# A state-space scan: output written over its gates, ScalarE's products placed between its decays, delta*u in two buffers

## The edit

- The product of result and gate is written over the gate tile `sz`; the ring `yz` is gone, and each channel block has its own semaphore of stores. In SyncE's program the store of the last chunk's result comes first in a step; the next gates are loaded in steps 4 to 7, after the store of that block.
- `du` has two buffers. GpSimd makes the next chunk's delta\*u after its product with C in steps 6, 7, 9 and 10, instead of 9, 10, 11 and 12.
- The turning of the rows of B moves from step 13 to the end of step 11; the four turnings of delta\*u move from steps 14 and 15 (two in each) to the second slice of steps 12, 13, 14 and 15.
- ScalarE's four products of a transposed tile stand one behind each of the four decays of a step, instead of all behind the fourth; the copy of the state stands behind the first decay.
- At the start, the rows of B are loaded ahead of the inputs.

```diff
+    DU_AT = {6: 0, 7: 1, 9: 2, 10: 3}
...
-        du = m.sb("s2_du", [P, ND, TC])
+        du = [m.sb(f"s2_du{i}", [P, ND, TC]) for i in range(2)]
-        yz = [m.sb(f"s2_yz{i}", [P, TC]) for i in range(2)]
...
-                    sp.dma_start(D["yz"][d * P:(d + 1) * P, c * TC:(c + 1) * TC], yz[n % 2][:]).then_inc(yz_out[n % 2], 16)
+                    sp.dma_start(D["yz"][d * P:(d + 1) * P, c * TC:(c + 1) * TC], sz[:, d, :]).then_inc(yz_out[d], 16)
...
+                load_rows(0)
                 for d in range(ND):
                     load_inputs(0, d)
-                load_rows(0)
...
+                    if g == 0 and c:
+                        store(c - 1, d)
+                    if g == 1 and c:
+                        sp.wait_ge(yz_out[d], 16 * c)
+                        load_gate(c, d)
                     if g == 0 and c + 1 < NC:
                         sp.wait_ge(d_done, c * ND + d + 1)
                         load_inputs(c + 1, d)
...
-                    if g == 0 and c:
-                        store(c - 1, d)
-                        load_gate(c, d)
...
-                    if c:
-                        pool.wait_ge(turned, c * NTAKE)
-                        pool.wait_ge(du_copied, sum(T < c * Q for T in DVE_AT))
+                    if c >= 2:
+                        pool.wait_ge(turned, (c - 1) * NTAKE)
+                        pool.wait_ge(du_copied, sum(T < (c - 1) * Q for T in DVE_AT))
...
-                    if 9 <= q < 9 + ND and c + 1 < NC:
-                        delta_u(c + 1, q - 9)
+                    if q in DU_AT and c + 1 < NC:
+                        delta_u(c + 1, DU_AT[q])
...
-                    for t in range(JT):
-                        mul = nc.scalar.activation(dubT[:, n, t, :], duT[:, t, :], ACT.Copy, scale=bT[:, t, at:at + 1])
-                    mul.then_inc(made, 1)
+                    nc.scalar.activation(dubT[:, n, t, :], duT[:, t, :], ACT.Copy,
+                                         scale=bT[:, t, at:at + 1]).then_inc(made, 1)
...
-                    if q in MAKE:
-                        make(c, *MAKE[q])
-                    if T:
-                        keep_state(T - 1)
+                        if T and n == 0:
+                            keep_state(T - 1)
+                        if q in MAKE:
+                            make(c, *MAKE[q], n)
                     if c + 1 < NC:
-                        if q == 13:
+                        if q == 11:
                             take_rows(c + 1)
-                        elif q in (14, 15):
-                            take_du(c + 1, 2 * (q - 14))
-                            take_du(c + 1, 2 * (q - 14) + 1)
+                        elif q >= 12:
+                            take_du(c + 1, q - 12)
...
-                    if n >= 2:
-                        dve.wait_ge(yz_out[n % 2], 16 * (n // 2))
-                    nc.vector.tensor_tensor(yz[n % 2][:], p_y[d][:], sz[:, d, :], ALU.mult).then_inc(yz_ready, 1)
+                    nc.vector.tensor_tensor(sz[:, d, :], p_y[d][:], sz[:, d, :], ALU.mult).then_inc(yz_ready, 1)
...
-                            if q == 13 and n == 0:
+                            if q == 11 and n == 3:
                                 turn_rows(c + 1)
-                            elif q in (14, 15) and n in (0, 2):
-                                turn_du(c + 1, 2 * (q - 14) + n // 2)
+                            elif q >= 12 and n == 1:
+                                turn_du(c + 1, q - 12)
```

More of the change, by code:

```diff
@@ L378, in mixer_scan @@
         hc_ready, sum_done, d_done, yz_ready = S("hc_ready"), S("sum_done"), S("d_done"), S("yz_ready")
-        yz_out = [S(f"yz_out{i}") for i in range(2)]
+        yz_out = [S(f"yz_out{d}") for d in range(ND)]
         def wait_scans(eng, n):
@@ L447, in _ @@
                             load_c(i)
-                    if g == 0 and c:
-                        store(c - 1, d)
-                        load_gate(c, d)
                 for d in range(ND):
                     store(NC - 1, d)
-                for i in range(2):
-                    sp.wait_ge(yz_out[i], 16 * NC * ND // 2)
+                for d in range(ND):
+                    sp.wait_ge(yz_out[d], 16 * NC)
             @block.gpsimd
@@ L460, in delta_u @@
                     pool.wait_ge(du_in[d], 32 * (c + 1))
-                    if c:
-                        pool.wait_ge(turned, c * NTAKE)
-                        pool.wait_ge(du_copied, sum(T < c * Q for T in DVE_AT))
-                    pool.tensor_tensor(du[:, d, :], delta[c % 2][:, d, :], u[:, d, :], ALU.mult).then_inc(du_ready, 1)
+                    if c >= 2:
+                        pool.wait_ge(turned, (c - 1) * NTAKE)
+                        pool.wait_ge(du_copied, sum(T < (c - 1) * Q for T in DVE_AT))
+                    pool.tensor_tensor(du[c % 2][:, d, :], delta[c % 2][:, d, :], u[:, d, :], ALU.mult).then_inc(du_ready, 1)
                 def product(T):
@@ L473, in product @@
                     pool.wait_ge(b_in[i % RB], 16 * (i // RB + 1))
-                    pool.tensor_tensor(h[T % RH][:], du[:, d:d + 1, :].to_broadcast([P, GN, TC]),
+                    pool.tensor_tensor(h[T % RH][:], du[c % 2][:, d:d + 1, :].to_broadcast([P, GN, TC]),
                                        rep_b[i % RB][:], ALU.mult).then_inc(pool_dbu, 1)
@@ L496, in take_rows @@
                     act.wait_ge(turned, c * NTAKE + 1)
+                    if c:
+                        act.wait_ge(made, c * len(PE_G) * GN * JT)
                     nc.scalar.copy(bT[:], p_m[:, 0, 0:JT * NS].rearrange("p (t n) -> p t n", n=NS)).then_inc(turned_taken, 1)
@@ L510, in copy_du, with make @@
                         act.wait_ge(dbu_ready, n)
-                    nc.scalar.copy(p_m[:, 0, :], du[:, d, :]).then_inc(du_copied, 1)
-                def make(c, i, n):
+                    nc.scalar.copy(p_m[:, 0, :], du[c % 2][:, d, :]).then_inc(du_copied, 1)
+                def make(c, i, n, t):
                     last = (c * len(PE_G) + i) * ND * GN
-                    if last:
+                    if last and t == 0:
                         act.wait_ge(back_mm, last - GN + n + 1)
@@ L625, in turn_du @@
                     for d in range(ND):
-                        tr = pe.transpose(p_m[:, 0, d * P:(d + 1) * P], du[:, d, t * P:(t + 1) * P], ident[:])
+                        tr = pe.transpose(p_m[:, 0, d * P:(d + 1) * P], du[c % 2][:, d, t * P:(t + 1) * P], ident[:])
                     tr.then_inc(turned, 1)
@@ L632, in turn_back @@
                     k = T * GN + n
-                    pe.wait_ge(made, (c * len(PE_G) + PE_G.index(g)) * GN + n + 1)
+                    pe.wait_ge(made, ((c * len(PE_G) + PE_G.index(g)) * GN + n + 1) * JT)
                     wait_scans(pe, k - RD + 1)
```

## The computation

```python
deltaA = jnp.exp(jnp.einsum('bld,dn->bldn', delta, A))
dBu = jnp.einsum('bld,bln,bld->bldn', delta, Bm, u)

def step(state, inp):
    dA_t, dBu_t, C_t = inp
    state = dA_t * state + dBu_t
    y_t = jnp.einsum('bdn,bn->bd', state, C_t)
    return (state, y_t)
...
y = ys.transpose(1, 0, 2) + u * D_param
y = y * jax.nn.silu(z)
return y @ W_out.T
```

## The kernel as it stood

| | |
|---|---|
| time, median of 3 | 3620.12 us (3619.97 to 3624.29) |
| the profiled execution: time / span | 3623.26 us / 3621.5 us |
| the scan in the trace | VectorE's first product at 260.70 us, its last scans at 1134.8 us |
| one stretch of 109 us in the scan (509 to 618 us) | VectorE busy 92.93, GpSimd 85.98, TensorE 82.06, ScalarE 68.25 us |
| mean of one scan of 512 positions on VectorE | 1264 ns (input made by VectorE or GpSimd), 1275 ns (turned back by TensorE) |
| GpSimd's delta\*u of one channel block, mean | 1283 ns |

### Profiler output for the unedited kernel

The page is one execution under the profiler, slowest core; times in us unless marked ns, Lnnn a source line. Parts: engine busy times, 40 slices in busy tenths (PEclk is TensorE's granted clock), DMA queues, the critical chain, the costliest instruction groups (busy, mean ns, idle before and its releaser), DMA issues. The chain is left out here.

```text
span 3621.5 us, 47244 instructions
## 1 busy us (share of the span) xinstructions
PE 3063.9 (85%) x14616; PEld 1367.4 (38%) x14617; DVE 2655.2 (73%) x4941; ACT 2037.6 (56%) x4072; POOL 1012.3 (28%) x860
## 2 busy tenths in 40 slices
PE   8857777777777689899999999999999997729993
PEld 3324343443344555222333333333333322616662
DVE  6758888888886547888889888988876764623335
ACT  6766656656563124566777777677777765202221
POOL 0008777887775115200011000210000103240003
PEclk9868898988888899999999999999999999759997
DMA  4253332433332316200010001100000001541113
GB/s 154 107 157 90 105 94 73 102 94 106 99 76 83 102 54 184 57 13 7 13 41 20 13 7 33 29 12 13 16 7 2 3 4 47 205 157 32 33 33 102
DMA packets 176442, 233.33 MB, mean 64 GB/s; under 512 B 34946, under 2 KB 112004, under 8 KB 175860
## 3 DMA queue, kind: packets, MB, share of 16 engines
q1 hardware_dynamic: 169732, 208.97, 20.2%
q0 software_dynamic: 6512, 21.89, 1.7%
HBM read 156.76 MB, written 73.66 MB: 64 GB/s over the span
## 5 line engine op out<-in xcount | busy, mean ns | idle before, releaser
L1513 ACT ACTIVATE xt<-s_p 128x512 f32<-128x512 f32 (+3 forms) x2304 | 1115.0, 582 | 481.1 <-PE s_p L1409 479.4
L1535 DVE TENSOR_REDUCE s_mx<-s_p 128x1 f32<-128x512 f32 x1792 | 1096.2, 679 | 169.1 <-PE s_p L1398 168.8
L1398 PE MATMUL s_p<-s_ks,s_qs 96*128 96x512 bf16 (+3 forms) x2304 | 821.8, 365 | 36.2 <-DVE s_mx L1535 27.8
L1409 PE MATMUL s_p<-s_qs,s_ks 99*128 99x512 bf16 (+3 forms) x2304 | 820.5, 365 | 20.4 <-ACT xt L1513 11.0
L487 POOL TENSOR_TENSOR s_hC<-s_h,s_rep_c 128x2048 f32<-128x2048 f32 x128 | 579.6, 4533 | 204.7 <-DVE s_h L603 204.6
L649 PE MATMUL s_p_y<-s_hC,ident 128*128 128x512 f32 x1024 | 521.4, 630 | 39.3 <-POOL s_hC L487 39.3
L1364 POOL TENSOR_SCALAR_AFFINE_SELECT xt<-xt 128x128 f32<-128x128 f32 x512 | 150.8, 294 | 1443.9 <-ACT xt L1513 1418.2
L1428 PE MATMUL s_p_oT<-xt,s_v 128*17 128x512 f32 (+3 forms) x4608 | 515.6, 564 | 0.0
L1398 PEld LDWEIGHTS s_p<-s_ks,s_qs 96*128 96x128 bf16 x2304 | 223.0, 97 | 526.9 <-DVE s_mx L1535 301.3
L603 DVE TENSOR_TENSOR_SCAN s_h<-s_dA,s_state,s_p_op 128x512 f32<-128x512 f32 x256 | 322.6, 1275 | 76.5 <-PE s_p_op L636 59.6
L1409 PEld LDWEIGHTS s_p<-s_qs,s_ks 99*128 99x128 bf16 x2304 | 222.1, 97 | 343.3 <-ACT xt L1513 233.8
(11 more groups left out here) (225 smaller groups left out, 2923.0 us busy)
## 6 DMA issues: line engine op xcount, KB each, us to landing
s_rep_c<-bc SPq DMA_DIRECT2D x32, 1024.0 KB, 8.8
s_rep_b<-bc SPq DMA_DIRECT2D x16, 1024.0 KB, 8.8
qk<-s_ks SPq DMA_DIRECT2D x66, 128.0 KB
sz<-s_sz SPq DMA_DIRECT2D x32, 256.0 KB, 2.4
u<-s_u SPq DMA_DIRECT2D x32, 256.0 KB, 2.7
delta<-s_delta SPq DMA_DIRECT2D x32, 256.0 KB, 2.0
s_delta<-delta SPq DMA_DIRECT2D x32, 256.0 KB, 3.0
s_u<-u SPq DMA_DIRECT2D x32, 256.0 KB, 3.5
```

What stands on the lines that cost most here:

```text
L1398: mm = nc.tensor.matmul(p[:, 0:w], qs[0:SR, q_slot(ph), hh * TC + i * P:hh * TC + (i + 1) * P], ks[0:SR, k_slot(G, kc), hh * TC:hh * TC + ...
L1409: nc.tensor.matmul(p_2[k % R2B][:, off:TC], ks[0:SR + 3, k_slot(G, g), hh * TC + x * P:hh * TC + (x + 1) * P], qs[0:SR + 3, q_slot(ph), hh ...
L1513: nc.scalar.activation(pt[j % RPQ][:, hh, off:TC], p_2[k % R2B][:, off:TC], ACT.Exp, scale=DH ** -0.5).then_inc(exp_ready, 1)
L1535: nc.vector.reduce_max(mx[:, ph % 2, hh * 4 + i, kc:kc + 1], p_1[n % R1B][:, 0:w], AXX).then_inc(s1_taken, 1)
```

## Forecast, written ahead of the run

The prediction took VectorE to set the scan's time, with only its gaps to be won. Its terms, 32 + 8 + 5 - 5 = 40 us, gave 3580 us, with 3564 to 3599 us in 8 cases of 10.

## On the chip

The kernel now needs 0.5% less time.

The changed kernel takes 3603.02 us (median of 5 runs, 3598.13 to 3608.95) against 3621.18 us: a ratio of 0.995, with a 95% interval of 0.9937 to 0.9964. It is 18 us faster; 40 had been forecast. On another chip the ratio was 0.9955 (0.9939 to 0.9971). The profiled execution has a span of 3599.0 us, 22.5 us less than before; from VectorE's first product to its last product with a gate it is 22.7 us less (884.9 and 862.2 us).

What follows compares the result with a forecast made beforehand.

Steps and rivals of the forecast that it cites:

- What sets the time: In the scan VectorE sets the time: its scans follow each other with few gaps, and only its gaps can be won.
- The 32.3 us of waiting for stores go whole: Before VectorE's product with the gate: no product waits for a store any more, so all 32.3 us are won.
- 5 us more from TensorE's recovery in steps 4 to 7: TensorE's recovery after the gap made by the store was counted as a gain of 5 us.
- The wait for delta\*u stays and moves to step 12, with a gap of 4.3 us: VectorE's wait for TensorE only changes place, to step 12: 0.7 us more than now, 5 us lost in seven chunks.
- The double buffer wins little, as GpSimd works without a pause: The second delta*u buffer was said to win little, since GpSimd works without a pause there; no separate size given.
- 8 us from ScalarE's order: Moving the neighbours of ScalarE's decays brings some 1 us a chunk, 8 us in the sum.
- The rows of B first: At the start, loading the rows first changes under 1 us.
- The way that was named to a slower kernel: State copy ahead of three decays opens 0.5 us in each of 128 steps: 64 us, 3644 us; chance of slower 0.04.

## Looking back

### Why the prediction was wrong

The main cause of the outcome: writing the product over the gates takes 32.6 us of waiting out of steps 0 to 3 of the chunks and alone makes the kernel 0.84% faster (ratio 0.9916); in the whole change TensorE takes back 13 us of it in steps 4 to 7 (7 us where the gates alone were changed), and a delta\*u that comes too late for its new place in step 12 takes back another 4 to 12 us in steps 12 to 15, so that 0.5% is left. With that one wait removed, and a constant tile turned in place of delta\*u so that the work stays the same, the ratio is 0.984.

- **What sets the time.** The prediction said that VectorE does, and that only its gaps can be won. That is the step that failed. VectorE was the busiest engine of a chunk (92.9 of 109 us), but in steps 4 to 7 and 12 to 15, where its scans read slices that TensorE turns back, it goes at TensorE's pace: a slice in 1.30 us, of which 0.43 is the turning and 0.86 the sum of an earlier step. In steps 4 to 7 of the changed kernel TensorE was busy for 23.53 of 23.53 us, VectorE for 20.37. A share of busy time over the whole chunk hides that.
- **The 32.3 us of waiting for stores go whole.** As a wait they did: steps 0 to 3 of all chunks fell from 276.4 to 241.5 us, with 1.8 us of the first chunk's among it, which is ScalarE's. As time they didn't. Of the 5.28 us that VectorE waited in the second chunk, TensorE idled in the last 0.9 only; in the rest it turned slices ahead and came back from half to full clock (1.08 us for four transposes shortly ahead of the wait, 0.60 in it). So its work of steps 4 to 7 was partly done when VectorE came.
- **5 us more from TensorE's recovery in steps 4 to 7.** The prediction took it that TensorE, once free of the gap that the store had made, would do these steps faster. The term had the wrong sign: they rose from 177.8 to 191.1 us. Against -5 that is 18 us, about the whole difference between the 40 us forecast and the 22.7 us by which the scan shrank in the trace. With the products of u and D of two channel blocks taken out of these steps, and nothing else changed, they fell to 174.1 us and the ratio to 0.9888, while VectorE and ScalarE did the same work: TensorE's own work is what was there. A further part is its clock. In the changed kernel TensorE reached full clock 3.1 to 3.6 us into step 4; where the wait for delta\*u in the chunk's last steps was taken out and nothing was changed in these, it did so 0.9 to 1.2 us into step 4, and the steps took 22.6 us a chunk instead of 24.1.
- **The wait for delta\*u stays and moves to step 12, with a gap of 4.3 us.** Right in the wait itself and near in its size: GpSimd ended the last delta\*u at 453.51 us, with step 12 begun at 447.31, and VectorE waited 3.86 us in one chunk and 4.75 in another. Its cost against before was put at 0.7 us a chunk, 5 in seven. It was 4.0 us in one execution and 11.8 in another (194.2 us before, 198.2 and 206.0 after), since TensorE, which went into the wait at half clock, came back from it now at full and now at half clock; the prediction had no term for the clock. The Trainium skill, "TensorE: Matmul & The Clock Gate", Part 1, says that the default state is throttled and that activity releases the throttle; the trace agrees where it came back at half clock: the granted clock was 0.50 from 879.5 to 887.5 us, and the four transposes of a slice took 0.60 us again only at 888.91, after TensorE had worked without a gap from 883.14. In the chunk that came back at full clock the granted clock over the same 8 us was 0.89.
- **The double buffer wins little, as GpSimd works without a pause.** True as the change uses it, and the largest miss of what could be had: with GpSimd's part as in the change and the turnings left in their old steps 14 and 15 the ratio was 0.9844 (3569.63 us), with steps 12 to 15 down from 194.2 to 177.4 us; how much of this is ScalarE's new order no run separates. With the turnings in the new steps and no wait it was 0.984. The earlier delta\*u was worth something; the move of the turning to step 12 used it up. The Trainium skill, "GPSIMD Engine Reference", section 3.1, gives 4497 ns for a tensor_tensor add of 2048 fp32 elements on GpSimd; here a multiply of that size takes 4531 ns, so two such products ahead of a delta\*u are 9 us and no small shift.
- **8 us from ScalarE's order.** Near: steps 8 to 11 fell by 6.1 us and the first chunk's steps 0 to 3 by 1.8. Waits of 0.5 us for GpSimd's product in step 11 are new and are in that sum.
- **The rows of B first.** Under 1 us was said, and no effect stands out from the spread: between the two profiled executions the first product came 3.0 us later (263.73 for 260.70), but in the same kernel on the other chip at 260.44.

The way that was named to a slower kernel, 0.5 us in each of 128 steps behind the copy of the state, did not come: VectorE's waits for that copy are 2.5 us in all, and those for decays 13.6 us against 13.0. What stays open is why one run of the same program has its half-clock chunks in all seven places and another in four.

### What to carry to other kernels

Before a wait is counted as won, see what the other engines do during it: an engine that works ahead in it gives back its part later, and in the stretch that follows it may be the one that sets the pace. TensorE may also get its full clock back in such a wait, and pay for it in the next stretch once the wait is gone. Ask stage by stage which engine is busy without a gap, as a step between equal instructions that is longer than elsewhere (1.30 for 1.19 us) shows a limit that no wait list names. An operation that must wait for another engine shouldn't be put in front of work that a third engine needs at once; a few microseconds later in the program it may cost only its own 0.43 us.

### What the runs showed of the hardware

- A matmul stage that stands for 2.4 us may come back at either clock: four transposes behind the same wait took 0.63 us in one chunk and 1.09 in another, and the part of the chunk 26.9 and 29.6 us; ahead of the wait they took 1.06 us in both. The size of a small wait is thus not its price.
- A long stand of TensorE is paid behind it. After one of 11.85 us four transposes took 1.09 us at 395.97 and 0.60 only at 401.72, though TensorE worked between them without a gap.
- Adding one 128x512 f32 tile in PSUM takes TensorE 0.86 us at full clock and 1.71 at half (start to start in the timeline, 396.85 and 398.56 us). The Trainium skill, "FP8 and Floating Point Precision", TensorE Precision Notes, says that true FP32 takes four passes, and "TensorE: Matmul & The Clock Gate", Part 1, gives 215.7 and 426.7 ns from start to start of back-to-back matmuls of 512 columns at the two clocks; four times that is an estimate of 0.863 and 1.707 us, which the trace bears out.
- The releaser in brackets can mislead when two releases fall together: a gap of 0.85 us that bore ScalarE's name vanished when a matmul of 0.86 us was moved away.
